# Folding a value bias into an output bias, and making POOL's residual additions wait for VectorE's normalisation

## The chip, the cores and the metric

One core of one Trainium2 chip runs the whole program. The time is device microseconds of one execution, and the figure of a kernel is the median of its runs. The core's engines are TensorE (PE; its weight loads are listed as PEld), VectorE (DVE), ScalarE (ACT), GpSimd (POOL) and SyncE (SP), which issues most DMAs. Each runs its own instructions in order, and they wait for one another by semaphores.

## What is computed

Four sequences of 512 tokens with 256 features go through four gated blocks (stage A is the first three of them, stage B the last). The reference, cut to this:

```python
x = x + tanh(g_xattn[0]) * L0_xattn(layernorm(x), ctx, ctx, Wq, Wk, Wv)        # one causal head
x = x + tanh(g_ffn[0])   * L0_ffn(layernorm(x), weight, bias)                  # product on a 6-bit grid
x = x + tanh(g_xattn[1]) * L1_xattn(layernorm(x), ctx, ctx, in_w, in_b, out_w, out_b)
x = x + tanh(g_ffn[1])   * L1_ffn(layernorm(x), ...)                           # two layers, local attention

def L1_xattn(q, k, v, in_w, in_b, out_w, out_b):     # 16 heads of 16
    qp, kp, vp = q @ w_q.T + b_q, k @ w_k.T + b_k, v @ w_v.T + b_v
    attn = softmax(heads(qp) @ heads(kp).T * 0.25)
    return merge(attn @ heads(vp)) @ out_w.T + out_b
```

The rows of `attn` sum to one, so the bias `b_v` passes through the attention unchanged: it adds `b_v @ out_w.T` to every row of the output.

## The kernel before

Products that need full precision are split in a high and a low part (`_hi`, `_lo`) and take three matmuls each (lines 1367 to 1369). ScalarE makes the high part, VectorE or POOL the low part.

**The start.** SP loads constants into SBUF by DMAs that all count on one semaphore, `const_loaded`; four engines wait for all 20 before they begin. TensorE multiplies two weights into `wa` (line 1389), ScalarE copies it out (line 812) and makes the high parts of four weights (line 816: `wv`, `win`, `wout`, `wa`). VectorE meanwhile puts one weight on the 6-bit grid, multiplies `fbias` and `obias` by their gates (lines 1053 and 1054) and then makes the low parts (line 1057).

**Stage A** works on four batches, 0 to 3. A batch has a chain of steps (`chain`) on all engines: attention of the first block (`s`), its feed-forward on the grid (`s scale`, `s grid`, `s dt`, `s ff`), the projections of the second attention (`p`), and the output of the attention two batches earlier (`x co`, `x op`, `x yln`, `x yn`). The scores and values of the second attention run as a stream of 64 steps per batch: TensorE multiplies (line 1478), VectorE takes a maximum of 128x512 (line 1141), TensorE multiplies again in the other orientation (line 1498), ScalarE takes the exponential (line 884), and TensorE multiplies by the values (line 1509). The chain of batch 0 runs alone. That of each later batch is woven into the stream of the batch before it: the list `SLOTS` says after which of the 64 steps each step of the chain comes. Every engine walks the same list and does what it has a handler for.

Three places in the chain matter here:

- `s norm` with 1: POOL makes `rstd` (line 679) and, right behind it, adds `fbias` to the whole residual, 128x1024 (line 693, `x1b`, whose memory is that of `xb`). VectorE normalises the same residual in four pieces of 128x256 (line 1010), takes `absmax` (line 1028), `qscale` (1030) and `qrec` (1032), and POOL then makes `scaled` (line 698).
- `p ln`, `x res`, `p xn`: VectorE takes statistics of `x2`, POOL makes `rstd1`, VectorE normalises (line 1010), TensorE transposes (line 1381). `x res` is POOL's addition of `obias` to `x2` (line 718); before, it waits only for `x2`.
- `p vp`: TensorE makes the values, ScalarE copies them to `v1`, and POOL adds `bv` in four pieces of 128x256 (line 724). `x yn`, VectorE's normalisation of the block's output (line 1010, into `x2b`), has the same slot 38.

Of the kernel before, what the change touches and what calls it, by code (L numbers as in the profile page):

```python
# [25 lines left out]
P = 128  # L26
# [20 lines left out]
SLOTS = (0, 1, 1, 3, 4, 6, 8, 10, 10, 13, 15, 15, 17, 18, 20, 20, 22, 22, 22, 24, 25, 26, 29, 30, 27, 28, 32, 33, 36, 35, 35, 31, 32, 33, 33, 38,  # L47
         38, 38, 38, 39, 41, 44, 44, 47, 45, 49, 51, 52, 54, 55, 62, 63)
# [144 lines left out]
def build(nc, io, phases="ABC"):  # L193
    with ExitStack() as ctx:
# [24 lines left out]
        with ExitStack() as a:  # L219
# [12 lines left out]
            bv = sb("bv", [P, DIM], F32, a)  # L232
# [163 lines left out]
        v1_done = signal("v1_done", 2)  # L396
# [126 lines left out]
        def _(sp):  # L523
# [4 lines left out]
            if "A" in phases:  # L528
# [8 lines left out]
                sp.dma_start(bv[:], io["bv"]).then_inc(const_loaded.sem, 16)  # L537
# [119 lines left out]
        def _(pool):  # L657
# [23 lines left out]
            if "A" in phases:  # L681
# [6 lines left out]
                def s_ln(it, n):  # L688
                    pool.wait_ge(s_meanvar.sem, s_meanvar.at(it, n + 1))
                    reciprocal_root(s_vareps, s_rstd, it, n + 1, meanvar[:, :, 1], vareps[:], rstd[:])  # L690
                    if n == 1:

                        pool.tensor_tensor(x1b[:], x1[:], fbias[:].unsqueeze(1).to_broadcast([P, TT, DIM]),
                                           ALU.add).then_inc(x1b_done.sem, 1)
# [19 lines left out]
                def x_res(it):  # L714
                    pool.wait_ge(x2_done.sem, x2_done.at(it, 2))
# [4 lines left out]

                def p_vp(it, tp):
                    pool.wait_ge(v1_copied.sem, v1_copied.at(it, tp + 1))
                    for t in range(2 * tp, 2 * tp + 2):
                        last = pool.tensor_tensor(v1[:, it % 2, t, :, 0:XD], v1[:, it % 2, t, :, 0:XD], bv[:].rearrange("p (h d) -> p h d", d=XD), ALU.add)
                    last.then_inc(v1_done.sem, 1)
# [10 lines left out]
                pool.wait_ge(const_loaded.sem, 16 * 20)  # L736
                pool.wait_ge(seed_q.sem, 11)
                handlers = {("s", "ln"): s_ln, ("s", "scale"): s_scale, ("s", "grid"): s_grid, ("p", "ln"): p_ln, ("p", "vp"): p_vp,
# [55 lines left out]
        def _(act):  # L794
# [10 lines left out]
            act.wait_ge(const_loaded.sem, 16 * (20 if "A" in phases else 3))  # L805
            act.activation(tgate[:], gates[:], ACT.Tanh).then_inc(tgate_done.sem, 1)

            if "A" in phases:
                act.activation(bq4[:], bqk[:, 0, :], ACT.Copy, scale=XD ** -0.5).then_inc(tgate_done.sem, 1)
# [182 lines left out]
        def _(dve):  # L992
# [20 lines left out]
            if "A" in phases:  # L1013
# [21 lines left out]
                dve.wait_ge(const_loaded.sem, 16 * 20)  # L1035
# [18 lines left out]
                dve.tensor_scalar(obias[:], obias[:], tgate[:, 2:3], None, ALU.mult).then_inc(seed_q.sem, 1)  # L1054
                for n, (name, parts, cols) in enumerate(PIECES):
# [305 lines left out]
        def _(pe):  # L1361
# [13 lines left out]
            def tile_of(t):  # L1375
                return slice(t * P, (t + 1) * P)
# [393 lines left out]
```

## Time and profile before

| | |
|---|---|
| median of three runs | 1418.38 us (1413.06 to 1424.2) |
| the profiled execution's own time | 1417.47 us |
| its span in the trace | 1415.6 us |
| busy, share of the span: PE, DVE, ACT, POOL | 79%, 62%, 42%, 33% |
| mean granted clock of TensorE | 0.876 of full speed |

The span runs from the first to the last instruction of the trace; the time of an execution holds 1.87 us more. Busy shares are means over stages that have different limits. A granted clock of 1.00 is the higher of TensorE's two levels (2.4 GHz), 0.50 the lower (1.2 GHz); a value between is a stretch with both.

### The profile page before, as it was taken

How to read it: one execution, taken by the hardware profiler on the slowest of the kernel's cores; microseconds unless marked ns; L12 is line 12 of the kernel's file. 1: busy time of each engine (PE TensorE's matmuls, PEld its weight loads, DVE VectorE, ACT ScalarE, POOL GpSimd, SP SyncE). 2: the span in 40 equal slices, each digit the busy share in tenths (PEclk: the TensorE clock that was granted, in tenths of full speed). 3: DMA queues.
4: the chain of work that ended last, by engine and by line, in shares of the span. 5: the costliest groups of instructions: out<-in, count | busy, mean ns of one | idle time of the engine just before them, and what ended most of it. 6: DMA issues, size and time to landing. Idle time of an engine off the chain costs nothing.

```text
span 1415.6 us, 19372 instructions
## 1 busy us (share of the span) xinstructions
PE 1122.1 (79%) x6612; PEld 799.7 (56%) x6612; DVE 878.3 (62%) x2237; ACT 600.1 (42%) x1274; POOL 465.1 (33%) x363
## 2 busy tenths in 40 slices
PE   3538889888889884777798888798887788888867
PEld 3435445444443322567576676586686576676656
DVE  3546776776785732754856757668538657648642
ACT  2212455455445561353552642634643623624611
POOL 2230320230130000631642734626514625517412
PEclk9958788898987975797999999999988998999978
DMA  3023112123113203100000000100110100100000
GB/s 115 1 50 58 25 42 46 38 57 57 23 43 56 54 1 135 74 1 1 30 2 15 30 0 15 75 31 0 53 64 1 46 16 0 44 15 29 1 30 16
DMA packets 25032, 49.19 MB, mean 35 GB/s; under 512 B 5248, under 2 KB 16128, under 8 KB 24960
## 3 DMA queue, kind: packets, MB, share of 16 engines
q1 hardware_dynamic: 18048, 39.88, 10.7%
q10 hardware_dynamic: 6912, 8.39, 1.7%
q8 instruction: 40, 0.66, 0.2%
q14 instruction: 32, 0.26, 0.1%
HBM read 27.02 MB, written 8.39 MB: 25 GB/s over the span
## 4 chain that ended last, share of the span: by engine, by line
PE 53%; DVE 21%; ACT 9%; issue 8%; POOL 4%; DMA 2%; SPq 1%; ACTq 0%; DVEq 0%; POOLq 0%
PE bank L1367 10%; PE bank L1368 8%; PE bank L1369 8%; PE bank L1509 4%; PE bank L1478 4%; PE bank L1645 4%; PE bank L1381 4%; DVE nmax L1141 3%; PE bank L1629 3%; ACT prob L942 2%; PE bank L1612 2%; DVE xn L1010 1%; DVE rotated L1224 1%; DVE roped L1218 1%; POOL rnorm L748 1%
## 5 line engine op out<-in xcount | busy, mean ns | idle before, releaser
L1141 DVE TENSOR_REDUCE nmax<-bank 128x1 f32<-128x512 f32 x256 | 167.4, 682 | 43.3 <-PE bank L1478 42.5
L884 ACT ACTIVATE p<-bank 128x512 f32<-128x512 f32 x256 | 145.7, 595 | 113.7 <-PE bank L1498 111.7
L748 POOL TENSOR_TENSOR rnorm<-sumsq_f,half_neg 128x16 f32<-128x16 f32 x32 | 92.8, 2901 | 273.0 <-DVE sumsq_f L1222 273.0
L1478 PE MATMUL bank<-kstack,qstack 48*128 48x512 f32 x256 | 126.1, 542 | 53.3 <-DVE nmax L1141 37.7
L766 POOL TENSOR_TENSOR prob<-prob,erec 128x512 f32<-128x512 f32 (+1 forms) x128 | 121.6, 952 | 129.4 <-DVE erec L1256 127.3
L1498 PE MATMUL bank<-qstack,kstack 50*128 50x512 f32 x256 | 128.5, 553 | 2.4 <-ACT p L884 2.4
L1478 PEld LDWEIGHTS bank<-kstack,qstack 48*128 48x128 f32 x256 | 49.1, 208 | 141.7 <-DVE nmax L1141 90.7
L1367 PE MATMUL bank<-wqkv_hi,hT_hi 128*128 128x512 f32 x192 | 88.2, 460 | 45.8 <-DVE hT_lo L996 25.6
L677 POOL TENSOR_TENSOR vareps<-meanvar,ln_eps 128x4 f32<-128x4 f32 x16 | 3.2, 201 | 331.5 <-DVE meanvar L1005 331.5
L1367 PE MATMUL bank<-fT_hi,w_hi 128*128 128x512 f32 x192 | 85.9, 447 | 12.0 <-DVE gelu L1318 10.5
L1629 PE MATMUL bank<-identx,prob 128*128 128x128 f32 x448 | 64.7, 285 | 33.3 <-ACT probT L1711 18.8
L1368 PE MATMUL bank<-wqkv_lo,hT_hi 128*128 128x512 f32 x192 | 85.4, 445 | 0.0
L1509 PE MATMUL bank<-p,v 128*32 128x512 f32 x512 | 84.3, 737 | 0.7 <-ACT p L884 0.7
L1369 PE MATMUL bank<-wqkv_hi,hT_lo 128*128 128x512 f32 x192 | 83.4, 435 | 0.0
L1368 PE MATMUL bank<-fT_lo,w_hi 128*128 128x512 f32 x192 | 79.5, 414 | 0.0
L1369 PE MATMUL bank<-fT_hi,w_lo 128*128 128x512 f32 x192 | 79.3, 413 | 0.0
L1629 PEld LDWEIGHTS bank<-identx,prob 128*128 128x128 f32 x448 | 49.3, 144 | 52.8 <-issue 22.6
L1612 PE MATMUL bank<-kT,qT 64*128 64x256 f32 (+1 forms) x512 | 68.6, 388 | 13.3 <-DVE rotated L1224 8.8
L942 ACT ACTIVATE prob<-roped,nmax 128x256 f32<-128x256 f32 (+1 forms) x128 | 60.2, 472 | 43.6 <-DVE nmax L1248 43.4
L782 POOL TENSOR_TENSOR hidT_lo<-gelu,hidT_hi 128x512 fp32r<-128x512 f32 x48 | 61.6, 1284 | 44.6 <-DVE hidT_hi L1321 44.6
L1367 PEld LDWEIGHTS bank<-wqkv_hi,hT_hi 128*128 128x128 f32 x192 | 42.0, 219 | 59.6 <-DVE rotated L1224 22.4
L942 ACT ACTIVATE prob<-rotated,nmax 128x256 f32<-128x256 f32 (+1 forms) x128 | 60.3, 473 | 29.5 <-DVE nmax L1248 28.4
(253 smaller groups left out, 2933.7 us busy)
## 6 DMA issues: line engine op xcount, KB each, us to landing
kstack<-kpT_hi SPq DMA_DIRECT2D x64, 64.0 KB, 2.3
qstack<-qpT_hi SPq DMA_DIRECT2D x64, 64.0 KB, 2.3
y_in<-stream SPq DMA_DIRECT2D x8, 512.0 KB, 4.9
r<-stream SPq DMA_DIRECT2D x8, 512.0 KB, 3.3
wqkv_raw<-in_wqkv SPq DMA_DIRECT2D x2, 1536.0 KB, 7.3
w_raw<-in_w SPq DMA_DIRECT2D x2, 1536.0 KB, 8.2
xb<-in_x ACTq DMA_DIRECT2D x4, 512.0 KB, 4.0
cb<-in_ctx ACTq DMA_DIRECT2D x4, 512.0 KB, 5.1
```

The source lines that it names most:

```text
L748: pool.tensor_tensor(rnorm[:], sumsq_f[:], half_neg[:], ALU.pow).then_inc(rnorm_done.sem, 1)
L766: pool.tensor_tensor(prob[:, c, :, lo:], prob[:, c, :, lo:], erec[:, n, :].unsqueeze(2).to_broadcast([P, 2, 2 * P - lo]), ALU.mult).then_i ...
L884: act.activation(p1[:, n % XRING, (k % XG) * SEQ:(k % XG + 1) * SEQ], bank[:, 5 + k % 2, :], ACT.Exp).then_inc(p1_done.sem, 1)
L942: last = act.activation(prob[:, c, i, lo:], masked[c][:, i, lo:], ACT.Exp, bias=nmax[:, n, i:i + 1], scale=-1.0, accum_out=esum[:, n, i:i ...
L1141: dve.tensor_reduce(nmax1[:, qt, col:col + 1], bank[:, 3 + i % 2, :], X_AXIS, ALU.max, negate=True).then_inc(nmax1_done.sem, 1)
L1367: pe.matmul(out, lh, rh, start=start and k == 0, stop=False)
L1368: pe.matmul(out, lh, rl, start=False, stop=False)
L1369: last = pe.matmul(out, ll, rh, start=False, stop=stop and k == n - 1)
L1478: pe.matmul(bank[:, 3 + i % 2, :], qstack[rows, g, jj, tile_of(qt)], kstack[rows, g, jj, :], start=True, stop=True).then_inc(s1_psum.sem, 1)
L1498: pe.matmul(bank[:, 5 + k % 2, :], kstack[rows, g, jj, tile_of(kt)], qstack[rows, g, jj, :], start=True, stop=True).then_inc(s1T_psum.sem, 1)
L1509: last = pe.matmul(bank[32 * j:32 * j + XV, 2, :], v1[:, it % 2, kt, 8 * (j // 2) + 2 * g + j % 2, :], p1[:, (XH * it + n) % XRING, j * SE ...
L1629: last = pe.transpose(bank[:, 5 + c % 2, tile_of(2 * i + k)], prob[:, c, i, tile_of(k)], ident)
```

## The change

Three things are changed. First, `bv` is no longer added to the values. At the start, TensorE turns it (its rows are all alike) into columns with two transposes, ScalarE copies them out, TensorE multiplies them by the transposed output weight, and VectorE adds the result, times the gate, to `obias`. To that end `bv` is loaded by two DMAs into the buffer `mixed`, in runs of 32 numbers, and the count of constant DMAs becomes 21. Second, POOL's addition of `fbias` waits for the end of VectorE's normalisation `s norm` 1. Third, POOL's addition of `obias` waits for the end of `p xn` instead of for `x2`, and its slot moves from 45 to 50, behind that of `p xn` (49).

```diff
-         38, 38, 38, 39, 41, 44, 44, 47, 45, 49, 51, 52, 54, 55, 62, 63)
+         38, 38, 39, 41, 44, 44, 47, 50, 49, 51, 52, 54, 55, 62, 63)
...
-                sp.dma_start(bv[:], io["bv"]).then_inc(const_loaded.sem, 16)
+                for j in range(2):
+                    sp.dma_start(mixed[:, 0, :].rearrange("p (k j r) -> p k j r", k=4, j=2)[:, :, j, :],
+                                 io["bv"][:, j * P:(j + 1) * P].rearrange("p (k r) -> p k r", k=4)).then_inc(const_loaded.sem, 16)
...
                     if n == 1:
+                        pool.wait_ge(s_xn.sem, s_xn.at(it, 2))
                         pool.tensor_tensor(x1b[:], x1[:], fbias[:].unsqueeze(1).to_broadcast([P, TT, DIM]),
                                            ALU.add).then_inc(x1b_done.sem, 1)
...
                 def x_res(it):
-                    pool.wait_ge(x2_done.sem, x2_done.at(it, 2))
+                    pool.wait_ge(p_xn_done.sem, p_xn_done.at(it, 1))
...
-                def p_vp(it, tp):
-                    pool.wait_ge(v1_copied.sem, v1_copied.at(it, tp + 1))
-                    for t in range(2 * tp, 2 * tp + 2):
-                        last = pool.tensor_tensor(v1[:, it % 2, t, :, 0:XD], v1[:, it % 2, t, :, 0:XD], bv[:].rearrange("p (h d) -> p h d", d=XD), ALU.add)
-                    last.then_inc(v1_done.sem, 1)
...
+                act.wait_ge(bv_fold.sem, 1)
+                act.activation(mixed[:, 1, :], bank[:, 5, 0:DIM], ACT.Copy).then_inc(bv_fold.sem, 1)
                 act.activation(bq4[:], bqk[:, 0, :], ACT.Copy, scale=XD ** -0.5).then_inc(tgate_done.sem, 1)
...
                 dve.tensor_scalar(obias[:], obias[:], tgate[:, 2:3], None, ALU.mult).then_inc(seed_q.sem, 1)
+                dve.wait_ge(seed_q.sem, 11)
+                dve.wait_ge(bv_fold.sem, 3)
+                dve.scalar_tensor_tensor(out=obias[:], in0=bank[:, 4, 0:DIM], scalar=tgate[:, 2:3], in1=obias[:], op0=ALU.mult, op1=ALU.add).then_inc(seed_q.sem, 1)
...
                     last.then_inc(wa_ready.sem, 1)
+                turn(5, [mixed[:, 0, tile_of(k)] for k in range(KD)]).then_inc(bv_fold.sem, 1)
+                pe.wait_ge(bv_fold.sem, 2)
+                for k in range(KD):
+                    last = pe.matmul(bank[:, 4, 0:DIM], mixed[:, 1, tile_of(k)], stage_a[:, piece_at["wout"] + k * DIM:piece_at["wout"] + (k + 1) * DIM],
+                                     start=k == 0, stop=k == KD - 1)
+                last.then_inc(bv_fold.sem, 1)
...
                     if n == 0:
-                        pe.wait_ge(v1_done.sem, v1_done.at(it, 2))
+                        pe.wait_ge(v1_copied.sem, v1_copied.at(it, 2))
```

## Rows read from the trace of the kernel before

**Rows 1.** The page, chain that ended last: shares by engine.
```profile
PE 53%; DVE 21%; ACT 9%; issue 8%; POOL 4%; DMA 2%; SPq 1%; ACTq 0%; DVEq 0%; POOLq 0%
```

**Rows 2.** Line 1010 on VectorE: ns of one piece, shortest, median, longest.
```profile
L1010 DVE TENSOR_SCALAR xn<-x,meanvar,rstd x32: 392/402/2499, 60.1 to 419.2; 128x256 f32<-128x256 f32 x32
```

**Rows 3.** Timeline, first batch: start, duration, instruction, idle before and releaser.
```profile
60.05 2.41 POOL L693 TENSOR_TENSOR xb<-x,fbias 128x1024 f32<-128x1024 f32 x1
...
60.12 3.47 DVE L1010 TENSOR_SCALAR xn<-x,meanvar,rstd 128x256 f32<-128x256 f32 x4 [1.41 <-POOL rstd L679]
...
63.62 1.22 DVE L1028 TENSOR_REDUCE absmax<-xn 128x32 f32<-128x1024 f32 x1
64.88 0.18 DVE L1030 TENSOR_SCALAR qscale<-absmax 128x32 f32<-128x32 f32 x1
...
65.53 1.96 POOL L698 TENSOR_TENSOR v<-xn,qrec 128x1024 f32<-128x1024 f32 x1 [3.06 <-DVE qrec L1032]
```

**Rows 4.** Timeline, second batch, the same place.
```profile
150.78 3.40 DVE L1010 TENSOR_SCALAR xn<-x,meanvar,rstd 128x256 f32<-128x256 f32 x4 [0.83 <-POOL rstd L679]
154.10 0.68 DVE L1141 TENSOR_REDUCE nmax<-bank 128x1 f32<-128x512 f32 x1
...
154.84 0.79 PE L1478 MATMUL bank<-kstack,qstack 48*128 48x512 f32 x1 [2.46 <-DVE nmax L1141]
...
155.94 0.18 DVE L1030 TENSOR_SCALAR qscale<-absmax 128x32 f32<-128x32 f32 x1
```

**Rows 5.** Timeline, first batch, the normalisation before the query projection.
```profile
87.58 3.40 DVE L1010 TENSOR_SCALAR xn<-x,meanvar,rstd 128x256 f32<-128x256 f32 x4 [1.41 <-POOL rstd L679]
...
91.03 1.97 PE L1381 MATMUL bank<-identx,xn 128*128 128x128 f32 x8 [7.51 <-DVE xn L1010]
```

**Rows 6.** Timelines of POOL, VectorE and TensorE, third batch, normalisation of y.
```profile
286.05 2.96 POOL L724 TENSOR_TENSOR v<-v,bv 128x256 f32<-128x256 f32 x4
...
286.11 3.04 DVE L1010 TENSOR_SCALAR x2b<-x,meanvar,rstd 128x256 f32<-128x256 f32 x4 [0.24 <-POOL rstd L679]
...
289.81 0.50 PE L1478 MATMUL bank<-kstack,qstack 48*128 48x512 f32 x1 [1.77 <-DVE nmax L1141]
```

**Rows 7.** Timelines of POOL and VectorE, third batch, statistics beside a subtraction.
```profile
282.11 2.64 POOL L729 TENSOR_TENSOR kpT_lo<-proj,kpT_hi 128x512 fp32r<-128x512 f32 x2 [0.36 <-DVE kpT_hi L1135]
...
282.89 1.39 DVE L1000 BATCH_NORM_STATS2 stats<-x 128x6 f32<-128x256 f32 x4
```

**Rows 8.** Timeline of the start.
```profile
15.28 3.75 PE L1389 MATMUL bank<-p 128*128 128x256 f32 x8 [15.28 <-DMA p<-in_woutT]
...
19.06 0.38 ACT L812 ACTIVATE p<-bank 128x256 f32<-128x256 f32 x1 [1.32 <-PE bank L1389]
19.48 0.63 ACT L816 ACTIVATE wv_hi<-p 128x512 fp32r<-128x512 f32 x1
...
20.23 1.11 PE L1381 MATMUL bank<-identx,p 128*128 128x128 f32 x4 [1.21 <-DVE p L1049]
...
21.52 1.76 DVE L1057 TENSOR_TENSOR win_lo<-p,win_hi 128x1536 fp32r<-128x1536 f32 x1 [0.21 <-ACT win_hi L816]
```

**Rows 9.** DMA, windows 3:4, 556:562 and 562:572: packets, MB, share of 16 engines.
```profile
q10 hardware_dynamic: 356, 0.36, 103.0%
...
DMA packets 1292, 1.92 MB, mean 320 GB/s; under 512 B 637, under 2 KB 1000, under 8 KB 1292
...
q1 hardware_dynamic: 1292, 1.92, 98.3%
...
q1 hardware_dynamic: 1844, 3.87, 102.6%
```

**Rows 10.** Busy by engine (PE, PEld, DVE, ACT, POOL), then granted clock, DMA share, GB/s.
```profile
290.00:300.00 10.00, 9.60 (x60) 5.23 (x58) 6.70 (x12) 4.07 (x7) 0.49 (x1) 0.83 0.17 60
380.00:390.00 10.00, 9.33 (x46) 5.99 (x46) 6.80 (x12) 2.26 (x4) 1.58 (x1) 0.70 0.00 1
520.00:530.00 10.00, 9.14 (x30) 2.88 (x30) 0.68 (x2) 5.08 (x10) 0.00 (x0) 0.50 0.00 0
```

More of the change, by code:

```diff
@@ L46 @@
 XSTEPS = XH * TT
-SLOTS = (0, 1, 1, 3, 4, 6, 8, 10, 10, 13, 15, 15, 17, 18, 20, 20, 22, 22, 22, 24, 25, 26, 29, 30, 27, 28, 32, 33, 36, 35, 35, 31, 32, 33, 33, 38,
-         38, 38, 38, 39, 41, 44, 44, 47, 45, 49, 51, 52, 54, 55, 62, 63)
+SLOTS = (0, 1, 1, 3, 4, 6, 8, 10, 10, 13, 15, 15, 17, 18, 20, 20, 22, 22, 22, 24, 25, 26, 29, 30, 27, 28, 32, 33, 36, 35, 35, 31, 32, 33, 33, 38, 38,
+         38, 38, 39, 41, 44, 44, 47, 50, 49, 51, 52, 54, 55, 62, 63)
 LOADS = ((1, 1), (2, 8), (3, 20))
@@ L231, in build @@
             bq4 = sb("bq4", [P, KD], F32, a)
-            bv = sb("bv", [P, DIM], F32, a)
             fbias = sb("fbias", [P, DIM], F32, a)
@@ L395, in build @@
         v1_copied = signal("v1_copied", 2)
-        v1_done = signal("v1_done", 2)
+        bv_fold = signal("bv_fold", 0)
         stack_loaded = [signal(f"stack_loaded_{g}", 192) for g in range(XG)]
@@ L734, in x_yln @@
                     reciprocal_root(y_vareps, y_rstd, it, 1, meanvar1[:, :, 1], vareps1[:], rstd1[:])
-                pool.wait_ge(const_loaded.sem, 16 * 20)
-                pool.wait_ge(seed_q.sem, 11)
-                handlers = {("s", "ln"): s_ln, ("s", "scale"): s_scale, ("s", "grid"): s_grid, ("p", "ln"): p_ln, ("p", "vp"): p_vp,
+                pool.wait_ge(const_loaded.sem, 16 * 21)
+                pool.wait_ge(seed_q.sem, 12)
+                handlers = {("s", "ln"): s_ln, ("s", "scale"): s_scale, ("s", "grid"): s_grid, ("p", "ln"): p_ln,
                             ("p", "kp"): lambda it, m: x_proj(it, m, kpT, m),
@@ L804, in _ @@
                 load_batch(0)
-            act.wait_ge(const_loaded.sem, 16 * (20 if "A" in phases else 3))
+            act.wait_ge(const_loaded.sem, 16 * (21 if "A" in phases else 3))
             act.activation(tgate[:], gates[:], ACT.Tanh).then_inc(tgate_done.sem, 1)
             if "A" in phases:
+                act.wait_ge(bv_fold.sem, 1)
+                act.activation(mixed[:, 1, :], bank[:, 5, 0:DIM], ACT.Copy).then_inc(bv_fold.sem, 1)
                 act.activation(bq4[:], bqk[:, 0, :], ACT.Copy, scale=XD ** -0.5).then_inc(tgate_done.sem, 1)
@@ L1032, in block_scales @@
                     dve.reciprocal(qr, qs).then_inc(sig.sem, 1)
-                dve.wait_ge(const_loaded.sem, 16 * 20)
+                dve.wait_ge(const_loaded.sem, 16 * 21)
                 wq = stage_a[:, WFF:WFF + KD * DIM]
@@ L1385, in _ @@
                 pe.wait_ge(const_set.sem, 11)
-                pe.wait_ge(const_loaded.sem, 16 * 20)
+                pe.wait_ge(const_loaded.sem, 16 * 21)
                 for m in range(KD):
```

## The prediction

> **What bounds the kernel now.** I read the chain that ended last first. Its shares by engine [rows 1] say that no single engine sets the time: TensorE carries 53% of the span and VectorE 21%, so a VectorE instruction that is stretched can cost time even though TensorE is the busiest engine. I then read the chain in order of time over stage A, the part that the change touches (0 to 553 us of 1415.6). Where the change acts, the chain does not run through POOL's long additions. It runs through the VectorE normalisation beside them.
>
> The groups by line show why [rows 2]. A normalisation is four pieces of 128x256. The median piece takes 0.402 us, the longest 2.499 us. The timeline of the first batch shows the long one [rows 3]: POOL begins the addition of `fbias` (2.41 us) at 60.05, VectorE begins its first piece at 60.12, and the four pieces together take 3.47 us. The first piece ends when the addition ends. So one piece is held for 2.499 - 0.402 = 2.10 us, and undisturbed the four would take 3.40 - 2.10 = 1.30 us. The same happens in the next batch (3.40 us, [rows 4]), in two more like it, and beside the addition of `obias` in the first batch [rows 5]. Beside the four shorter additions of `bv` the normalisation of y takes 3.04 us [rows 6]. Not every VectorE instruction is held: four statistics instructions ran beside POOL's subtraction, from 282.89, in 1.39 us [rows 7], their usual time.
>
> **The change part by part.**
>
> *The `fbias` addition waits for the second normalisation (four batches).* The normalisation falls from 3.40 to 1.30 us. But the addition, 2.35 to 2.41 us, now starts where the normalisation ends. Queued behind its wait on POOL is `s_scale`, which needs `qrec` from VectorE. What is late next is therefore either the addition itself or a VectorE instruction that it holds.
> First batch [rows 3]: the normalisation ends at 61.45, the addition runs to about 63.85, and `absmax` (1.22 us, a reduction) ends at 62.7. Then comes `qscale`, a one-source instruction of the kind that is held in rows 2, only smaller. No row shows it beside an addition. If it is held, it ends 0.16 us after the addition (as the held piece does), at 64.0 instead of 65.06, and `scaled` on POOL starts 1.05 us earlier. If it is not held, `scaled` waits only for the addition, and starts at 63.85 instead of 65.53, 1.7 us earlier. If the reduction is held too, it starts at 63.85 and the gain is nothing (a further 0.2 us lost). I take the middle value, because rows 2 and 7 split by kind of instruction in just this way: gain 1.05.
> The other three batches [rows 4]: a maximum of 0.68 us stands between normalisation and `absmax`, so the addition (to 154.5) is further along when `qscale` comes up at 153.9. Held, it ends at 154.65 instead of 156.12: gain 1.45 each. Unheld: 2.1 each. With the reductions held: 0. TensorE's score matmul waited 2.46 us for that maximum [rows 4], so it takes up the whole shift. Together 1.05 + 3 x 1.45 = 5.4 us (0 to 8.0).
> The Trainium skill (SBUF — State Buffer, the section on which engine ports contend) says that VectorE and GpSimd share one port pair as an exclusive lock, taken by copies, casts and tensor-scalar operations but never by reductions on this chip. By that rule `qscale` is held and `absmax` is not, which is the value taken above.
>
> *The `obias` addition waits for the third normalisation.* Only the first batch gains: there it is the normalisation of 3.40 us at 87.58, and TensorE stands idle until its end and begins at 91.03 [rows 5]. Gain 2.10 us, all on the chain, since TensorE's transposes wait for it. The next instructions on VectorE, the splits of the transposed `x2`, meet the last 0.6 us of the moved addition; were they held, that would be lost. They are two-operand instructions, unlike the held ones, so I take 0. In the later batches the addition already ran before the statistics, between the outputs of the feed-forward and `rstd1`, and held nothing; moving it from slot 45 to 50 puts it in a stretch where POOL is free until the `qp` subtractions. Queued behind the new wait are only those subtractions, which need much later data. Gain and cost 0.
>
> *The `bv` additions go.* They are 16 of about 0.74 us on POOL. In the first two batches nothing on the chain stands beside them. In the third and fourth they stand beside the normalisation of y, 3.04 us instead of 1.30 [rows 6]: 1.74 us each, 3.5 together. TensorE waited 1.77 us for the maximum behind it, so it can take the gain up. The wait of the value matmuls moves to an earlier signal and was not the last one.
>
> *The fold itself, at the start.* ScalarE must now wait for the two transposes before it makes `bq4` and the two copies of `wa`. In the trace, one of these copies ran under the matmuls at 17.36 and the other at 19.06 behind their end, and `wv_hi` started at 19.48 [rows 8]. Now both stand behind the last matmul (19.03), two transposes (1.11 / 4 = 0.28 each), the copy of the turned bias and `bq4`: 0.56 + 0.38 + about 0.1 (an estimate, it has two columns) + one more `wa` copy 0.38 = 1.4 us. It goes through to the end of the start, as VectorE already waits 0.21 us for `win_hi` there [rows 8]. The two product matmuls (3.75 / 8 = 0.47 each) and the VectorE addition to `obias` run while ScalarE copies. Were that cover gone they would cost 1.4 us more.
> The bias comes in by two DMAs of 512 pieces of 128 B instead of one of 128 pieces of 1 KB. All constants are waited for together and the DMA engines are full at the time, so their extra work is on the chain. A 1 KB packet takes 1.03 x 16 / 356 = 0.046 engine-us [rows 9]. A small one: the stretch from 556 to 562 took 0.983 x 6 x 16 = 94 engine-us for 1.92 MB and 637 packets under 512 B, and at the 42.4 engine-us per MB of the stretch of large packets (1.026 x 10 x 16 / 3.87) the bytes account for 81, which leaves 0.020 per small packet [rows 9]. So 1024 packets less the 128 removed (5.9 engine-us) add between (20.5 - 5.9) / 16 = 0.9 and (47 - 5.9) / 16 = 2.6 us. With the one more issue on SP of about half a microsecond the upper end is 3.1. The lower end is 0, if the bytes, which are the same, are all that counts; below that nothing speaks for a gain. 128 B is nearer to the small ones: I take 1.2 us.
>
> **Sum.** Gains 5.4 + 2.1 + 3.5 = 11.0, start 1.4 + 1.2 = 2.6, net -8.4 us against the profiled execution's 1417.47 (1.87 more than its span): 1409.1. The median of the runs is 0.91 above the profiled one, so the forecast is 1410. Stage B, from 553 us on, is untouched and shifts as a whole. With the unknown costs at their ends: 0 + 2.1 + 3.5 - 1.4 - 3.1 = 1.1 gained, 1417; or 8.0 + 2.1 + 3.5 - 1.4 = 12.2 gained, 1406.
>
> **The rivals.**
> *The lock only moves.* The addition, started later, holds `absmax` as well, and the second normalisation gains nothing. Then 5.6 - 2.6 = 3.0 us remain: 1415. Against it: rows 7. For it: no row has a reduction from SBUF beside an addition.
> *The clock gives a bonus.* After TensorE's wait for the y normalisation (1.77 us idle) its granted clock was 0.83 over the ten microseconds that follow, and 0.70 ten microseconds after the start of the last batch's second normalisation [rows 6, 10]: part of each stretch at the low level (1.2 GHz) instead of the high one (2.4 GHz). Work that is bound by TensorE loses up to half of the low time: 10 x 0.17 twice (the fourth batch's like the third's) and 10 x 0.30, 6.4 us. If the shorter waits keep the clock up, the time is 1404 or a little less.
> *The clock takes it back, and the kernel is slower.* Elsewhere it stands at 0.50 for whole stretches, as in 520 to 530 [rows 10]. The change shifts when TensorE is idle; if it comes to the low level for longer in the dense part of the stream, each microsecond there costs up to 0.5. From 17 us more at the low level the gain of 8.4 is gone; 26 us give 1423. For it: the runs of before differ by 11 us. Against it: all edits behind the start shorten waits.
> *The change doesn't do what it says.* If the pieces are long for another reason than POOL's addition, only the `bv` part helps: 3.5 - 2.6, 1417. Against it: the held piece ends with the addition every time, and with shorter additions (0.74 us) the pieces are shorter.
>
> **How the numbers follow.** Within 1% (14 us) is about what a measurement of this kernel can tell from no change. Forecast 0.55; lock moves 0.12; clock bonus 0.20; clock takes it back 0.08; not as said 0.05. The range from 1401 to 1420 takes in the bounds (1406 to 1417), the bonus with a little more, and half of the slower case. Faster by over 1% (under 1404.2) needs the bonus with the better bounds: 0.17. Slower by over 1% (over 1432.6) is the far end of the slower rival: 0.03.
>
> **What would show it.** Right: the four pieces of line 1010 at about 1.3 us everywhere; `scaled` starting 4.4 us after the normalisation starts in the first batch (5.4 before); no POOL instruction in the `bv` place; the start of the first context transposes (25.20 before) near 27.8. Wrong: `absmax` at over 2 us; the constants landing more than 3 us later; `qscale` at 0.18, which would mean a larger gain; TensorE's waits for the maxima longer elsewhere; a mean clock in stage A that differs.

## The result: 0.8% faster, about as forecast, but not by the sum

The kernel after the change takes 1408.54 us (1403.63 to 1415.86) against 1418.38 us; the ratio is 0.9918, with an interval from 0.9899 to 0.9937. The forecast was 1410. Its span in the trace is 1406.1 us, 9.5 less than before, at a mean granted clock of 0.875 (0.876 before).

Rows of the kernel after stand below by their own line numbers; L1008 is the normalisation that was L1010, L695 the addition of `fbias`, L700 `scaled`, L720 the addition of `obias`. First the timeline of the first batch, which answers to [rows 3, 5]: start, duration, instruction, idle before it and releaser.

```profile
61.67 1.38 DVE L1008 TENSOR_SCALAR xn<-x,meanvar,rstd 128x256 f32<-128x256 f32 x4 [1.41 <-POOL rstd L680]
...
63.09 1.22 DVE L1026 TENSOR_REDUCE absmax<-xn 128x32 f32<-128x1024 f32 x1
...
63.13 2.37 POOL L695 TENSOR_TENSOR xb<-x,fbias 128x1024 f32<-128x1024 f32 x1 [1.50 <-DVE xn L1008]
...
64.34 1.20 DVE L1028 TENSOR_SCALAR qscale<-absmax 128x32 f32<-128x32 f32 x1
...
66.01 1.96 POOL L700 TENSOR_TENSOR v<-xn,qrec 128x1024 f32<-128x1024 f32 x1 [0.51 <-DVE qrec L1030]
...
88.90 1.38 DVE L1008 TENSOR_SCALAR xn<-x,meanvar,rstd 128x256 f32<-128x256 f32 x4 [1.41 <-POOL rstd L680]
...
90.33 1.97 PE L1382 MATMUL bank<-identx,xn 128*128 128x128 f32 x8 [5.49 <-DVE xn L1008]
```

The four pieces take 1.38 us in place of 3.47 and of 3.40. The addition starts where they end, `absmax` beside it keeps its 1.22 us, and `qscale` takes 1.20 in place of 0.18: it ends with the addition, at 65.54 against 65.50. From the start of the normalisation to that of `scaled` there are 4.34 us, 5.41 before. The next two rows are the second batch, which answers to [rows 4], and the two after them the third batch's normalisation of y and the score matmul behind it, which answer to [rows 6].

```profile
154.35 1.38 DVE L1008 TENSOR_SCALAR xn<-x,meanvar,rstd 128x256 f32<-128x256 f32 x4 [0.82 <-POOL rstd L680]
...
157.49 0.70 DVE L1028 TENSOR_SCALAR qscale<-absmax 128x32 f32<-128x32 f32 x1
...
289.32 1.38 DVE L1008 TENSOR_SCALAR x2b<-x,meanvar,rstd 128x256 f32<-128x256 f32 x4 [0.24 <-POOL rstd L680]
...
290.75 0.49 PE L1485 MATMUL bank<-kstack,qstack 48*128 48x512 f32 x1
```

The score matmul behind the normalisation of y no longer waits (1.77 us before). The matmuls by the values that follow take 1.06 us in place of 1.81, the same eight instructions; before first:

```profile
290.24 1.81 PE L1509 MATMUL bank<-p,v 128*32 128x512 f32 x8
...
291.79 1.06 PE L1516 MATMUL bank<-p,v 128*32 128x512 f32 x8
```

The next rows are the start, which answers to [rows 8]: SP's two issues of the bias, the first matmuls, the two transposes of the bias, ScalarE's copy of them, the first high part, and the transposes of the context that end the start.

```profile
5.36 2.31 SPq L537 DMA_DIRECT2D mixed<-in_bv  x2
7.71 1.34 SPq L539 DMA_DIRECT2D fbias<-in_fbias  x1
...
15.38 3.75 PE L1390 MATMUL bank<-p 128*128 128x256 f32 x8 [15.38 <-DMA p<-in_woutT]
...
18.93 0.63 PE L1382 MATMUL bank<-identx,mixed 128*128 128x128 f32 x2
19.60 0.38 ACT L806 ACTIVATE mixed<-bank 128x256 f32<-128x256 f32 x1 [4.12 <-PE bank L1382]
...
20.66 0.63 ACT L814 ACTIVATE wv_hi<-p 128x512 fp32r<-128x512 f32 x1
...
26.38 1.92 PE L1382 MATMUL bank<-identx,cb 128*128 128x128 f32 x8 [4.77 <-DVE wff_lo L1062]
```

The first matmul starts 0.10 us later than before, `wv_hi` 1.18 later, the context's transposes 1.18 later (26.38 against 25.20).

To add up where the time went I cut stage A at POOL's instructions, which both kernels have, and compare the distances between their starts (us). "Stage A" ends here at the last `rstd`. The output projection rows run from `scaled` to POOL's next step on the grid product (L706 before, L708 after), the query projection rows from the `rstd` ahead of the query projection to the first subtraction of `qp`.

| stretch | before | after | difference |
|---|---|---|---|
| start to the first `rstd` | 27.33 | 28.51 | +1.18 |
| second `rstd` to `scaled`, first batch | 6.46 | 5.39 | -1.07 |
| the same, three later batches, each | 6.85 | 5.35 | -1.50 |
| third `rstd` to the subtraction of `qp`, first batch | 12.08 | 10.07 | -2.01 |
| `rstd` before the y normalisation to the next, third batch | 18.85 | 15.88 | -2.97 |
| the same, fourth batch | 18.92 | 15.87 | -3.05 |
| **these places together** | | | **-12.4** |
| fourth to fifth `rstd`: the stream begins | 46.79 | 51.27 | +4.48 |
| output projection, third batch | 13.29 | 15.36 | +2.07 |
| the same, fourth batch | 13.10 | 15.37 | +2.27 |
| two query projections after the y normalisations | 22.73 | 18.28 | -4.45 |
| the last stretch of stage A | 67.75 | 65.46 | -2.29 |
| all others | | | +2.0 |
| **to the end of stage A** | 550.61 | 542.31 | **-8.3** |

Stage B gives another 1.2. So the places that the change touches gained 12.4 us, more than the 8.4 forecast, and places that it doesn't touch gave 4.1 back. The moved addition of `obias` lies in the query projection rows; it is not what shortens them, as the same stretch of the second batch takes 12.13 us in both kernels. The table compares one profile with one. A second profile of each, described below, has the end of stage A at 557.16 (before) and 535.95 (after).

Where time came or went outside the touched places, the granted clock differs. The row "the stream begins" is cut here at the same two instructions in both kernels, before first (length, busy time of PE, PEld, DVE, ACT and POOL, then granted clock, DMA share, GB/s).

```profile
102.95:149.74 46.79, 35.35 (x149) 22.87 (x149) 29.81 (x64) 12.73 (x27) 1.23 (x3) 0.82 0.36 60
...
102.04:153.31 51.27, 40.83 (x149) 26.23 (x149) 29.89 (x64) 12.74 (x27) 1.23 (x2) 0.70 0.33 55
```

The same 149 matmuls keep TensorE busy for 5.5 us longer at the lower mean clock. Here are three windows of after, among them where it gave time back.

```profile
130.00:140.00 10.00, 9.55 (x31) 6.01 (x30) 6.53 (x14) 2.27 (x7) 0.00 (x0) 0.50 0.05 8
270.00:280.00 10.00, 10.00 (x42) 6.35 (x42) 4.54 (x8) 1.78 (x3) 0.00 (x0) 0.55 0.01 2
290.00:300.00 10.00, 9.13 (x66) 5.42 (x64) 8.09 (x16) 5.85 (x11) 0.00 (x0) 1.00 0.31 82
```

And the first two of the same windows of before (its third is in [rows 10], at 0.83).

```profile
130.00:140.00 10.00, 8.95 (x40) 5.86 (x39) 7.99 (x18) 2.94 (x8) 0.00 (x0) 0.83 0.12 21
270.00:280.00 10.00, 10.00 (x52) 6.67 (x51) 6.58 (x10) 2.84 (x5) 0.16 (x1) 0.83 0.13 54
```

At 130 to 140 the clock is at the lower level (1.2 GHz) throughout, and TensorE does 31 matmuls in 9.55 us where it did 40 in 8.95. At 270 to 280 it does 42 against 52. At 290 to 300 it is the other way: 66 against 60.

### The profile page after: what moved, and what is told of

It reads as the page before. It is cut to its first block, busy times and chain, and to the rows that moved or that the text cites. A ratio compares the mean times of both kernels' runs of the same rounds, so it can differ in the third digit from the quotient of the medians.

```text
span 1406.1 us, 19372 instructions
## 1 busy us (share of the span) xinstructions
PE 1123.8 (80%) x6618; PEld 802.3 (57%) x6618; DVE 868.4 (62%) x2238; ACT 599.2 (43%) x1275; POOL 453.8 (32%) x347
## 4 chain that ended last, share of the span: by engine, by line
PE 54%; DVE 21%; ACT 10%; issue 8%; POOL 4%; SPq 2%; DMA 1%; ACTq 0%; DVEq 0%; POOLq 0%
PE bank L1368 10%; PE bank L1369 9%; PE bank L1370 9%; PE bank L1516 4%; PE bank L1652 4%; PE bank L1485 4%; PE bank L1382 4%; DVE nmax L1142 3%; PE bank L1636 3%; ACT prob L940 2%; PE bank L1619 2%; DVE rotated L1225 1%; DVE roped L1219 1%; POOL rnorm L744 1%; DVE sumsq L1216 1%
## 5 line engine op out<-in xcount | busy, mean ns | idle before, releaser
L1619 PE MATMUL bank<-kT,qT 64*128 64x256 f32 (+1 forms) x512 | 68.8, 389 | 13.3 <-DVE rotated L1225 8.8
```

## The experiments

Two theories. *The sum*: the change is worth its local terms, which simply add up. *The clock*: the local terms are as priced, but what reaches the end is decided by where TensorE's clock falls to the lower level, and that moves with every edit, for both signs. Each ratio is against runs of the kernel before that were timed together with it.

### The waits alone, the fold alone, and both kernels again

The waits alone are the kernel before with these lines (the first wait stands ahead of the addition of `fbias`). The fold alone is the kernel after with them undone. The kernels before and after were profiled once more, unedited.

```diff
-         38, 38, 38, 39, 41, 44, 44, 47, 45, 49, 51, 52, 54, 55, 62, 63)
+         38, 38, 38, 39, 41, 44, 44, 47, 50, 49, 51, 52, 54, 55, 62, 63)
+                        pool.wait_ge(s_xn.sem, s_xn.at(it, 2))
-                    pool.wait_ge(x2_done.sem, x2_done.at(it, 2))
+                    pool.wait_ge(p_xn_done.sem, p_xn_done.at(it, 1))
```

> The kernel before with the two new waits of POOL's additions and the slot of the obias addition alone; bv is still added to the values by POOL and nothing is folded. Held-port theory (POOL's additions hold VectorE's normalisations): the second normalisation takes 1.4 us in all four batches and the third one in the first batch, qscale is held, and the y normalisations beside the bv additions still take 3.0 us. The gain is 5.4 + 2.1 = 7.5 us, ratio 0.995. Rival, POOL's smaller load (its 16 bv additions are what counts): nothing gained, ratio 1.000. Rival, the clock: the stretch after the y normalisations of the third and fourth batch keeps its granted clock of about 0.83, since that wait is still there, and the total may lie anywhere within 0.4% of no change.

> The changed kernel with the two waits and the slot of the obias addition as before; only the fold of bv stays. Held-port theory: the y normalisations take 1.4 us in the third and fourth batch (3.5 us gained), the second normalisations stay at 3.4 us, and the start is 1.2 us later as in the changed kernel: net gain 2.3 us, ratio 0.998. Rival, POOL's smaller load: the whole gain of the change, ratio 0.992. Rival, the clock: if the stretches behind the y normalisations, at 0.83 before, rise to 1.00 here too, that wait is what made the clock fall, and up to 3.4 us more are gained, ratio 0.996.

> The kernel before, unchanged, profiled once more. If the granted clock of stage A follows from what TensorE does, the ten-microsecond stretches show the same clock as in the first profile (0.50 in 260 to 270 and 440 to 450, 1.00 in 230 to 250). If it wanders by itself, stretches differ by 0.2 and more at places, and single gaps between the two traces of up to about 4 us are not the change's.

> The changed kernel, unchanged, timed and profiled once more beside the others: ratio 0.992. Held-port theory: every normalisation at 1.4 us again and qscale 1.2 us in the first batch, 0.7 in the others, exactly as in its first trace. Clock: if the gaps seen between before and after outside the changed places (4.5 us lost between 102 and 153 us, 3 us gained between 413 and 422 us) come again at the same size they belong to the change, otherwise they belong to the single execution.

Measured: the waits alone 1420.13 us, ratio 1.0007 (0.9987 to 1.0026); the fold alone 1416.89, 1.0001 (0.9972 to 1.003); after once more 1411.26, 0.9947 (0.9925 to 0.9968). The second profile of before took 1424.61. Each half alone is worth nothing that can be measured, though its local gains are there in full. For the fold that is no contradiction: its expected net gain of 2.3 us, a ratio of 0.998, lies inside its interval. For the waits it is, as the 7.6 us below would be a ratio of 0.9947. In the trace of the waits alone `qscale` is held as in after, the normalisation in the first batch takes 1.38 us, and that of y, beside the additions that this kernel keeps, 3.05:

```profile
62.77 1.38 DVE L1011 TENSOR_SCALAR xn<-x,meanvar,rstd 128x256 f32<-128x256 f32 x4 [1.41 <-POOL rstd L679]
...
65.44 1.20 DVE L1031 TENSOR_SCALAR qscale<-absmax 128x32 f32<-128x32 f32 x1
...
289.59 3.05 DVE L1011 TENSOR_SCALAR x2b<-x,meanvar,rstd 128x256 f32<-128x256 f32 x4 [0.24 <-POOL rstd L679]
```

By the stretches of the table the waits alone gain 1.08 + 3 x 1.49 + 2.02 = 7.6 us where they act, and the end of stage A still comes 2.3 us later than before (552.91). The granted clock of the same kernel shows where much of it went:

```profile
130.00:140.00 10.00, 9.55 (x31) 5.89 (x30) 6.82 (x15) 2.27 (x7) 0.00 (x0) 0.50 0.01 2
270.00:280.00 10.00, 10.00 (x42) 6.22 (x40) 4.50 (x8) 1.78 (x3) 0.00 (x0) 0.53 0.01 2
290.00:300.00 10.00, 7.47 (x39) 3.61 (x39) 7.48 (x14) 5.46 (x10) 2.48 (x4) 0.83 0.34 87
```

The first two are those of after: the give-back comes with the waits. The third is that of before: the better clock there does not. That one comes with the fold, whose trace has the same window at 1.00, and the next one at 0.62 in place of 0.87:

```profile
290.00:300.00 10.00, 8.87 (x62) 5.11 (x62) 7.64 (x13) 4.94 (x11) 1.60 (x1) 1.00 0.22 67
300.00:310.00 10.00, 9.26 (x40) 3.74 (x40) 8.84 (x24) 5.68 (x11) 1.99 (x3) 0.62 0.33 108
```

There are fourteen profiles in this study, two each of before and after. The window from 290 to 300 stands at 1.00 in each of the nine with the fold, and at 0.62 to 0.94 in the five without; the stretch from the `rstd` before the y normalisation to the next takes 15.9 to 16.0 us in the nine and 18.85 to 21.18 in the five. The stretch in which the stream begins takes 46.8 to 46.9 us in both profiles of before and with the fold alone, and 48.4 to 52.6 in all profiles with one wait or both, except the one of the last experiment. (The second profile of after has 48.95, so half of the table's +4.48 belongs to the single execution.) Its length follows its granted clock: 46.8 to 46.9 us at 0.82, 48.4 to 49.0 at 0.76 to 0.78, 51.2 to 52.6 at 0.70 to 0.73. The output projection of the third batch takes 12.7 to 13.3 us in the five profiles that lack one of the two waits and 15.2 to 15.5 in the nine that have both. That of the fourth batch takes one of the same two lengths without such a pattern (13.3 in a copy of after whose only other edit lies at the start). In both batches the short length goes with a granted clock of 0.74 to 0.87 and the long one with 0.62 to 0.67. The sum is refuted as a rule for the total, by the waits alone; that it is the clock is so far only seen beside the loss. And one profile of a kernel is not exact either: the last stretch of stage A took 67.75 us in one profile of before and 72.60 in the next.

### Each wait alone

The kernel before with the wait of the `fbias` addition and nothing else:

```diff
+                        pool.wait_ge(s_xn.sem, s_xn.at(it, 2))
```

And with the wait and the slot of the `obias` addition and nothing else:

```diff
-         38, 38, 38, 39, 41, 44, 44, 47, 45, 49, 51, 52, 54, 55, 62, 63)
+         38, 38, 38, 39, 41, 44, 44, 47, 50, 49, 51, 52, 54, 55, 62, 63)
-                    pool.wait_ge(x2_done.sem, x2_done.at(it, 2))
+                    pool.wait_ge(p_xn_done.sem, p_xn_done.at(it, 1))
```

> The kernel before with the wait of the fbias addition alone. Held-port theory: rstd to scaled 5.4 us in the first batch (6.5 before) and 5.35 in the others (6.85), 5.5 us in all. Giving-back theory: the stretch from scaled to the dequantised tile takes 15.4 us instead of 13.3 in the third and 13.1 in the fourth batch, because TensorE falls to the low clock later and stays there through the output projection; that gives back up to 4.2 us: ratio 0.999. Rival (no giving back): 0.996.

> The kernel before with the wait and the slot of the obias addition alone. At its place the first batch gains 2.0 us (first rstd1 to first qp subtraction 10.1 us instead of 12.1). Giving-back theory: all kernels with both waits but two needed 4.4 us more between the first statistics and the second normalisation of the second batch (46.8 us before, 51.2 with the waits), with a lower granted clock from 120 to 150 us; if this wait is what shifts the fall of the clock there, the stretch takes 51.2 us here too, and the kernel is 2 to 3 us slower than before, ratio 1.0015. Rival (the give-back comes from the fbias wait, or from the single execution): 46.8 us, ratio 0.9985.

Measured: 1419.3 us, ratio 1.0007 (0.9978 to 1.0035), and 1417.02, 0.9987 (0.9962 to 1.0012). Again the local gains are there: 6.46 to 5.38 and three times 6.85 to 5.36 with the first, 12.08 to 10.07 with the second. Of the first wait's 5.5 us (a ratio of 0.9961) nothing reaches the end. For the second this can't be told: its 2.0 us would be a ratio of 0.9986, which is what was measured, and no change lies in its interval too. The `fbias` wait was expected to lengthen the output projection in the third and fourth batch; it took 12.74 and 15.54 us, so only the fourth was longer. In the trace of the second one the loss begins ahead of its edit: from the first `rstd` to the second, where its program is that of before, it takes 38.44 us in place of 31.74, at this clock (1.00 in before):

```profile
40.00:50.00 10.00, 6.96 (x29) 5.36 (x28) 3.25 (x9) 2.59 (x8) 0.00 (x0) 0.67 0.00 0
```

So that piece of it is no effect of the wait: the clock also differs between executions of the same instructions, and a loss seen in one profile is not by itself the edit's. The ratios, from twelve runs each, are not touched by this.

### The start: one DMA for the bias, and the fold moved off ScalarE's chain

The kernel after with one DMA, the bias's numbers being laid out in the buffer's order in the input:

```diff
-                for j in range(2):
-                    sp.dma_start(mixed[:, 0, :].rearrange("p (k j r) -> p k j r", k=4, j=2)[:, :, j, :],
-                                 io["bv"][:, j * P:(j + 1) * P].rearrange("p (k r) -> p k r", k=4)).then_inc(const_loaded.sem, 16)
+                sp.dma_start(mixed[:, 0, :], io["bv"]).then_inc(const_loaded.sem, 16)
```

The kernel after with the fold later: ScalarE's copy of the turned bias behind the copies of `wff_hi`, the two product matmuls behind the turning of `wff`, and VectorE's addition to `obias` behind the first normalisation, with POOL's wait for it moved to the first `x res` (the lines of TensorE and POOL are not shown).

```diff
-                act.wait_ge(bv_fold.sem, 1)
-                act.activation(mixed[:, 1, :], bank[:, 5, 0:DIM], ACT.Copy).then_inc(bv_fold.sem, 1)
...
                    act.activation(wff[0][:, j, :], bank[:, 2 + j, 0:DIM], ACT.Copy).then_inc(seed_hi.sem, 1)
+                act.wait_ge(bv_fold.sem, 1)
+                act.activation(mixed[:, 1, :], bank[:, 5, 0:DIM], ACT.Copy).then_inc(bv_fold.sem, 1)
...
                     normalize(xn, x1 if n else xb, meanvar, rstd, s_xn)
+                    if it == 0 and n == 0:
+                        dve.wait_ge(seed_q.sem, 11)
+                        dve.wait_ge(bv_fold.sem, 3)
+                        dve.scalar_tensor_tensor(out=obias[:], in0=bank[:, 4, 0:DIM], scalar=tgate[:, 2:3], in1=obias[:], op0=ALU.mult, op1=ALU.add).then_inc(seed_q.sem, 1)
```

> The changed kernel with bv laid out so that one DMA of 128 runs of 1 KB brings it in, in place of two DMAs of 512 runs of 128 B each; 20 constant DMAs as before. The small runs cost the start 1.2 us by the prediction, 0.1 us by the trace of the changed kernel. If the prediction's price is right and something else hid it, the first matmul starts earlier than 15.28 us; if small runs cost nothing here, it starts at 15.3 us and the issue of bv on SP falls from 2.31 us to 0.44 us with no effect on the landing of the last constant. Time within 0.1% of the changed kernel.

> The changed kernel with the fold taken off the start's path: ScalarE copies the turned bias behind its weight copies, TensorE multiplies behind the turning of the quantised weight, VectorE adds to obias behind the first normalisation. If the 1.1 us by which the first context transposes start later (26.37 against 25.20 us, with constants landed only 0.1 us later) is ScalarE's wait for the transposes, as predicted, they start at 25.3 us here; wv_hi at 19.6 us. Rival (the added work itself, wherever it stands): they stay at 26.4 us, or the normalisation of the first batch is later by as much. Ratio to before 0.991, not to be told from 0.992.

Measured: one DMA 1409.86 us, ratio 0.9935 (0.9914 to 0.9955); the late fold 1404.81, 0.9892 (0.9859 to 0.9926). Both intervals overlap that of after. With one DMA the issue on SP falls from 2.31 to 0.43 us, and the first matmul starts 0.07 us earlier than in after:

```profile
5.46 0.43 SPq L536 DMA_DIRECT2D mixed<-in_bv  x1
...
15.31 3.75 PE L1388 MATMUL bank<-p 128*128 128x256 f32 x8 [15.31 <-DMA p<-in_woutT]
```

Between these two kernels the small pieces cost SP 1.9 us and the landing of the last constant less than 0.1. With the late fold the high parts and the context's transposes are back at the times of before (19.48 and 25.20):

```profile
19.41 0.63 ACT L814 ACTIVATE wv_hi<-p 128x512 fp32r<-128x512 f32 x1
...
25.19 1.92 PE L1385 MATMUL bank<-identx,cb 128*128 128x128 f32 x8
```

So the fold's cost at the start is ScalarE's chain, 1.1 us, and it can be hidden wholly.

### The addition of `fbias` out of `qscale`'s way

The kernel after with POOL's addition of `fbias` taken out of `s norm` 1 and put into `s dt`, a later step of the chain (the entry of `s_dt` in POOL's list of handlers is not shown):

```diff
-                        pool.wait_ge(s_xn.sem, s_xn.at(it, 2))
-                        pool.tensor_tensor(x1b[:], x1[:], fbias[:].unsqueeze(1).to_broadcast([P, TT, DIM]),
-                                           ALU.add).then_inc(x1b_done.sem, 1)
...
+                def s_dt(it, j):
+                    if j == 0:
+                        if it >= 2:
+                            pool.wait_ge(y_done.sem, y_done.at(it - 2, 1))
+                        pool.wait_ge(x1_done.sem, x1_done.at(it, TT))
+                        pool.tensor_tensor(x1b[:], x1[:], fbias[:].unsqueeze(1).to_broadcast([P, TT, DIM]),
+                                           ALU.add).then_inc(x1b_done.sem, 1)
```

The last kernel has this edit and the two of the start together.

> The changed kernel with POOL's fbias addition moved once more: from behind the second normalisation to the turning of the grid product (slot 39), behind the y normalisation. Held-port theory: qscale falls from 1.20 us (first batch) and 0.72 us (others) to 0.18 us and nothing on VectorE is held by this addition any more; scaled starts 1.2 us earlier in the first batch and 0.5 us in the others, 2.8 us in all against the changed kernel, ratio to before 0.990. Rival (the hold only moves on): the addition then holds another one-source VectorE instruction, such as a kp or qp cast, or delays x2, and nothing is gained against the changed kernel: 0.992.

> The changed kernel with the three edits of add_later, late_fold and one_dma together. Held-port theory: 2.8 us from qscale and 1.1 us from the start, 3.9 us below the changed kernel, ratio to before 0.989 (1404.5 us). Rival (the hold moves on, the start is given back in the first batch's waits): 0.992.

Measured: 1397.19 us, ratio 0.9846 (0.9817 to 0.9874), and all three edits together 1396.08, 0.9828 (0.9798 to 0.9858). Both beat the kernel before and after; between the two nothing can be told. `qscale` is back at 0.18 us, and the addition now stands behind the y normalisation:

```profile
257.29 0.18 DVE L1031 TENSOR_SCALAR qscale<-absmax 128x32 f32<-128x32 f32 x1
...
280.84 2.39 POOL L698 TENSOR_TENSOR xb<-x,fbias 128x1024 f32<-128x1024 f32 x1 [1.50 <-DVE x2b L1011]
```

Locally that is 1.02 + 3 x 0.52 = 2.6 us (4.37 and 4.83 in the stretches that are 5.39 and 5.35 in after). By the ratios (0.9846 against 0.9918) the total gained about 10 us, four times as much. Stage A up to its last `rstd` is a row of this window, after first:

```profile
15.00:542.31 527.31, 428.95 (x2090) 234.94 (x2090) 335.98 (x698) 228.28 (x427) 73.78 (x63) 0.82 0.19 38
```

And the kernel with the later addition:

```profile
15.00:528.55 513.55, 411.95 (x2086) 226.41 (x2090) 332.94 (x698) 227.78 (x427) 73.84 (x64) 0.86 0.19 39
```

TensorE is busy 17 us less with the same work (a few records are missing in one of them), at a clock of 0.86 in place of 0.82. Worked out from these rows, with a stretch at 0.50 counted as all low, (1 - 0.82) x 2 x 527 = 190 us at the lower level in after and 144 with the later addition. A second profile of after lies between the two (ending at 535.95 us, TensorE busy for 418.19, clock 0.84), so part of that difference belongs to the single execution. Why the later addition keeps the clock up is not shown.

### TensorE kept busy through the wait for the first query rows

Ahead of the first score matmul TensorE waits 8.05 us in after for the DMA of the query rows. Before has the same wait, 8.04 us, with the same slow matmul behind it (0.79 us); before first:

```profile
107.71 0.79 PE L1478 MATMUL bank<-kstack,qstack 48*128 48x512 f32 x1 [8.04 <-DMA qstack<-qpT_lo]
...
106.81 0.79 PE L1485 MATMUL bank<-kstack,qstack 48*128 48x512 f32 x1 [8.05 <-DMA qstack<-qpT_lo]
```

I filled this wait with matmuls whose result nobody reads: 16 of them in one kernel, 34 in the other, which is shown here.

```diff
+                    if it == 0 and i == 0:
+                        for n in range(34):
+                            pe.matmul(bank[:, 7, :], win[0][:, 0, tile_of(0)], x2T[0][:, 0, :], start=True, stop=True)
```

> The changed kernel with 16 matmuls of 128x512 whose result nobody reads put into TensorE's wait for the query rows of the first batch, just before the stream begins (a wait of about 7 us, in which they fit). They change no data and no other wait. If the 4.4 us given back between the first statistics and the second normalisation of the second batch (51.2 us against 46.8) are TensorE's granted clock, the clock from 110 to 150 us rises to near 1.00 and that stretch takes 46.8 us or less: ratio to before 0.989, some 4 us below the changed kernel. If they are anything else (a wait, a queue, the DMAs), it stays at 51 us and the ratio at 0.992 to 0.995.

> As the kernel with 16 idle matmuls, but with 34, since 16 took only 3.84 us of the 8.2 us wait, left TensorE idle for 4.4 us, and the low clock (0.79 us score matmuls) was back at the end of it. 34 should end where the query rows land (106.8 us). If the granted clock is what is given back between the first statistics and the second normalisation of the second batch, the score matmul at the stream's start takes 0.50 us instead of 0.79, the clock from 107 to 150 us stays near 1.00, that stretch takes 47 us or less instead of 51.3, and the ratio to before is near 0.990. If the clock falls there whatever TensorE did in the wait (as it fell at 122 us amid dense work in the kernel with 16), the stretch stays at 48 to 52 us and the ratio at that of the changed kernel, 0.992 to 0.995.

Measured: 16 matmuls 1408.84 us, ratio 0.9929 (0.9902 to 0.9956), which is that of after; 34 matmuls 1400.77, 0.9868 (0.9837 to 0.99). The intervals don't meet. With 16 the extra work ends early; TensorE then idles for 4.40 us, and the first score matmul runs at the lower level, 0.79 us, as in after:

```profile
98.58 3.84 PE L1483 MATMUL bank<-xT_hi,win_hi 128*128 128x512 f32 x16
...
106.82 0.79 PE L1488 MATMUL bank<-kstack,qstack 48*128 48x512 f32 x1 [4.40 <-DMA qstack<-qpT_lo]
...
130.00:140.00 10.00, 9.55 (x31) 6.04 (x30) 6.53 (x14) 2.27 (x7) 0.00 (x0) 0.50 0.05 8
```

With 34 the idle time is 0.29 us, the same matmul takes 0.49, and the window that stood at 0.50 stands at 1.00:

```profile
98.19 7.95 PE L1483 MATMUL bank<-xT_hi,win_hi 128*128 128x512 f32 x34
...
106.43 0.49 PE L1488 MATMUL bank<-kstack,qstack 48*128 48x512 f32 x1 [0.29 <-DMA qstack<-qpT_lo]
...
130.00:140.00 10.00, 8.58 (x44) 5.77 (x43) 7.66 (x18) 3.20 (x8) 0.00 (x0) 1.00 0.31 54
```

The stretch from the fourth `rstd` to the fifth takes 44.40 us, 51.29 with 16 matmuls and 51.27 in after. The two kernels differ in nothing but the number of idle matmuls, the stream's instructions are the same, and the wait itself ends at nearly the same time (106.4 against 106.8). That the length of the stream's beginning is set by TensorE's clock is thereby shown, and not only seen beside it. What differs between before and after is not shown by it: both wait equally long and start at the lower level, and the filled wait gains 6.9 us, more than the 4.5 given back. Before and after part later: from 120 to 130 us the clock is 1.00 in before and 0.77 in after, from 130 to 140 us 0.83 and 0.50. The Trainium skill (TensorE: Matmul & The Clock Gate, HAM oscillation — how this bites in real kernels) says that a TensorE that waits for a DMA between bursts falls back to the lower clock, so that the next burst starts cold. By that rule the first score matmul is slow behind the wait; the trace agrees, 0.79 us against 0.49.

## Why the prediction came out, step by step

**The normalisations (right).** The second one was to gain 1.05 + 3 x 1.45 = 5.4 us and gained 1.07 + 3 x 1.50 = 5.6. `qscale` was taken to be held and the reduction not; the rows show 1.20 against 0.18 us, and 1.22 unchanged. The Trainium skill (SBUF — State Buffer, Who interferes with whom) has tensor-scalar operations among those that take the shared port, and the trace agrees: `qscale` ends with the addition, and is back at 0.18 us once the addition is moved. The third normalisation was to gain 2.10 and gained 2.01, and the splits behind it were not held. So the rival in which the lock only moves did not happen, nor did the one in which the change doesn't do what it says.

**The y normalisations (the instruction right, the place worth more).** 1.74 us each was forecast; the instruction fell from 3.04 to 1.38, 1.66. The places gained 2.97 and 3.05: the spell at the lower level behind the wait went too (0.83 to 1.00 at 290 to 300, and 1.81 to 1.06 us for the matmuls by the values). That is the bonus of the second rival, in two of the three places where it was said to be. In the third, behind the last batch's second normalisation, it went the other way: at 380 to 390 the clock is 0.59 in place of 0.70, and the output projection there takes 2.27 us more.

**The start (the small pieces mis-sized).** ScalarE's chain was to cost 1.4 us and cost 1.08. From start to start the wait for the transposes took 0.44 in place of 0.56, the copy of the bias 0.28 in place of 0.38, and the two copies of `wa`, both free to run at once, 0.68 where the last of them alone had taken 0.42. The DMAs in runs of 128 B were to cost 1.2 us on the chain, and cost 0.10. This is the step that failed. It priced each small packet as 0.020 to 0.046 us of engine time. The DMA engines were busy for 75.4% of the first 16 us before and for 76.4% after, with 912 packets more: 2.6 engine-us, about 0.003 each. (Its lower bound of 0.9 us also took off the removed DMA's bytes without adding those of the new ones; with them it would be 1.3.) What the small pieces took instead was time of SP, which issues: 2.31 us for the pair in place of 0.44, and another 0.9 for the issue behind it. The last weight is issued 2.6 us later, but lands only 0.1 us later: a piece of it took a median of 5.7 us from issue to landing before, and 3.2 after. The Trainium skill (DMA: Bandwidth & Descriptors, Specifications) has a transfer below 512 B fall under the line rate; the estimate of 1.0 us from it missed as well, with 0.10 measured in after and 0.07 between two DMAs and one.

**The sum (wrong inside stage A).** The forecast added up local terms and let all the rest shift as a whole. In stage B, of which it said so, that missed by the 1.2 us gained there. In stage A the local terms came to 12.4 us with the start's 1.2 taken off, not to 8.4: 2.7 of the difference are put down to the clock behind the y normalisations, 1.4 are from the start, and the rest is small. Then 4.1 were given back in stretches that the change doesn't touch. The third rival (the clock takes it back) and the second (it gives a bonus) were put as alternatives, with 0.08 and 0.20. Both happened, in different places of one execution: +4.5, +2.1, +2.3 and 2.0 in small pieces against -4.5, -2.3 and the 2.7. That the total lay 1.5 us from the forecast rests on these nearly cancelling, and is luck to that extent. The parts show it: each alone has its local gain, and the interval of its total lies between -0.4% and +0.4%. For the two waits together and for the `fbias` wait that excludes the local sum; for the fold and the `obias` wait it does not.

**What stays open.** Which edit brings the clock down in which place. Keeping TensorE busy across one wait shows that the clock sets the length of the stream's beginning, and says nothing on the other places. Why the output projection of the fourth batch takes one of two lengths, 13.3 or 15.4 us, in kernels that differ little, and why two halves without a measurable gain make a whole worth 0.5 to 0.8%, is put down to the clock by its windows, not shown by an experiment.

## What to carry to other kernels

Where POOL adds beside a VectorE normalisation, look at the longest piece and not the median, and then at the next tensor-scalar instruction: a wait that clears one may put the hold on the other, and the kernel with the addition moved to a place with no such neighbour was faster than the one with the wait, though only a quarter of that was the hold. In a kernel whose clock falls and rises within a stage, a local gain that is exact in the trace need not reach the end: read the granted clock in windows on both sides, compare several profiles, and don't judge an edit by trying its parts one by one. The long wait of TensorE ahead of a dense stretch was worth filling here up to its end; filling half of it gave nothing.

## What was not expected of the hardware

- The clock also falls within work that looks dense. In after, TensorE is busy for 8.07 of the 10 us from 120 to 130 and 9.55 from 130 to 140, and the granted clock goes from 0.77 to 0.50. Filling half of TensorE's wait ahead of the stream (16 matmuls) changed none of these four figures by more than 0.02.
- Identical instructions took 31.74 us in two profiles of before and 38.44 in a kernel with the same program up to there, at clocks of 1.00 and 0.61 to 0.87 in the windows from 30 to 60.
- A DMA of 512 pieces of 128 B occupied SP's queue for about 1.15 us, one of 128 pieces of 1 KB for 0.43; neither showed in when the constants had landed, by more than 0.1 us.
